# Other places for a memory scan, for some attention units and for late products in a two-layer attention and expert kernel

**Profiler page.** How to read it: one execution, slowest core, us unless ns; L and a number is a source line. 1 busy time by engine, 2 the same in 40 slices (tenths; PEclk the granted TensorE clock), 3 DMA queues, 4 the chain that set the end, 5 groups by cost and what they waited for, 6 DMA issues and landing times.

```text
span 1227.1 us, 19106 instructions
## 1 busy us (share of the span) xinstructions
PE 1117.4 (91%) x7002; PEld 729.6 (59%) x7002; DVE 860.2 (70%) x1903; ACT 773.7 (63%) x1450; POOL 409.9 (33%) x347
## 2 busy tenths in 40 slices
PE   5899998999999998999989999899998999899767
PEld 4664476735767266763668446674576726676246
DVE  8776598656985489664895668965699548965272
ACT  3447684486655866478654777557675586647753
POOL 4222153413343153421524215352244314351042
PEclk9999998999989999999989999999999999999978
DMA  5100200011000110002000020001100010000000
GB/s 211 38 2 16 67 10 2 1 47 53 1 2 10 54 36 1 3 11 74 15 1 3 11 80 10 3 1 37 63 1 2 10 54 29 1 3 11 1 1 9
DMA packets 21572, 30.10 MB, mean 25 GB/s; under 512 B 2628, under 2 KB 17349, under 8 KB 21221
## 3 DMA queue, kind: packets, MB, share of 16 engines
q1 hardware_dynamic: 21480, 28.89, 7.3%
HBM read 20.07 MB, written 8.81 MB: 24 GB/s over the span
## 4 chain that ended last, share of the span: by engine, by line
PE 72%; ACT 15%; DVE 9%; issue 3%; POOL 1%; ACTq 0%; DVEq 0%; POOLq 0%
PE ps_u L621 18%; ACT probs L913 8%; PE ps_u L721 6%; PE ps_u L416 6%; PE ps_s L637 5%; PE ps_u L417 4%; PE ps_u L420 4%; PE ps_s L653 4%; PE ps_m L381 3%; PE ps_y L557 2%; PE ps_y L511 2%; PE ps_m L557 2%; DVE z L1416 2%; PE ps_m L511 2%; DVE smax L1391 2%
## 5 line engine op out<-in xcount | busy, mean ns | idle before, releaser
L1391 DVE TENSOR_REDUCE smax<-ps_s 128x2 f32<-128x1024 f32 x256 | 303.0, 1218 | 60.5 <-PE ps_s L637 59.8
L913 ACT ACTIVATE probs<-ps_s 128x1024 f32<-128x1024 f32 x256 | 245.3, 1023 | 42.6 <-PE ps_s L653 42.1
L621 PEld LDWEIGHTS ps_u<-w_sb,hid 128*128 128x128 f32 x2048 | 243.0, 192 | 38.0 <-ACT hid L897 25.5
L621 PE MATMUL ps_u<-w_sb,hid 128*128 128x128 f32 x2048 | 253.3, 277 | 10.3 <-ACT hid L897 9.8
L897 ACT ACTIVATE hid<-ps_u 128x512 f32<-128x512 f32 x256 | 151.6, 598 | 143.5 <-PE ps_u L420 140.8
L976 POOL TENSOR_TENSOR z<-z,part_y 128x512 f32<-128x512 f32 x96 | 130.9, 1364 | 165.4 <-ACT part_y L881 164.4
L881 ACT ACTIVATE part_y<-ps_u,cw 128x128 f32<-128x128 f32 x384 | 109.7, 370 | 93.7 <-PE ps_u L621 88.5
L721 PE MATMUL ps_u<-probs,v_aug 128*32 128x512 f32 x1024 | 136.4, 604 | 13.2 <-ACT probs L913 7.1
L416 PE MATMUL ps_u<-x_hi,w_hi 128*128 128x512 f32 x256 | 125.3, 490 | 6.2 <-ACT part_y L881 3.6
L637 PE MATMUL ps_s<-k_st,q_st 64*128 64x512 bf16 x512 | 92.4, 396 | 20.1 <-DVE smax L1391 19.9
L417 PE MATMUL ps_u<-x_hi,w_lo 128*128 128x512 f32 x256 | 103.5, 404 | 0.0
(11 more groups left out here) (292 smaller groups left out, 1912.2 us busy)
## 6 DMA issues: line engine op xcount, KB each, us to landing
scr_q<-work SPq DMA_DIRECT2D x8, 384.0 KB, 3.2
scr_k<-work SPq DMA_DIRECT2D x8, 384.0 KB, 2.5
q_st<-scr_q SPq DMA_DIRECT2D x32, 96.0 KB
k_st<-scr_k SPq DMA_DIRECT2D x32, 96.0 KB
x_next<-in_x SPq DMA_DIRECT2D x8, 256.0 KB, 2.7
q_st<-scr_q SPq DMA_DIRECT2D x32, 64.0 KB
k_st<-scr_k SPq DMA_DIRECT2D x32, 64.0 KB
out<-outb SPq DMA_DIRECT2D x8, 256.0 KB, 2.8
```

Of the source, the lines that this page charges most:

```text
L621: i = e.matmul(bank[:, t * P:(t + 1) * P], hid[:, m % RING, t * P:(t + 1) * P], w2_sb[:, m, :], start=c == 0, stop=c == 1)
L913: a(probs[:, v % 2, 2 * pair:2 * pair + 2, :], ps_s[:, 2 * pair:2 * pair + 2, :], ACT.Exp, scale=float(HD) ** -0.5).then_inc(w.p_ok, 1)
L1391: e.tensor_reduce(smax[:, t, first:first + 3:2], ps_s[:, bank:bank + 2, :], AX.X, ALU.max).then_inc(w.max_ok, 1)
```

**Old kernel.**

| what | value |
|---|---|
| median of 3 runs | 1228.13 us (1226.67 to 1231.31) |
| the profiled execution | 1229.21 us, span 1227.1 us |
| PE busy | 1117.4 us (91%), 7002 matmuls |
| DVE busy | 860.2 us (70%) |
| ACT busy | 773.7 us (63%) |
| POOL busy | 409.9 us (33%) |
| mean granted TensorE clock | 0.972 |
| chain that ended last | PE 72%, ACT 15%, DVE 9%, issue 3%, POOL 1% |

**Reference program.**

```python
xn = _layernorm(x)
s = _L0_attn_ref(xn, ...)              # 16 heads of 8, softmax over 512 positions
g = _silu(_L0_ffn_ref(xn, ...))        # two loops over 8 experts with 256 hidden features, dense products
x = x + s * g
xn = _layernorm(x)
s = _L1_attn_ref(xn, ...)              # "phase memory", below
g = _silu(_L1_ffn_ref(xn, ...))        # 8 experts, relu squared, top 2 of a sigmoid router
x = x + s * g

# the phase memory
magnitude = sigmoid(x @ W_mag.T + b_mag) * 5.0
weighted = magnitude * x
mem_r = cumsum(weighted * cos_phi, axis=1)
mem_i = cumsum(weighted * sin_phi, axis=1)
acc_mag = cumsum(magnitude, axis=1)
mr, mi = mem_r / sqrt(acc_mag + 1e-8), mem_i / sqrt(acc_mag + 1e-8)
phi_q = phi + x @ W_q.T + b_q
retrieved_r = mr * cos(phi_q) + mi * sin(phi_q)
retrieved_i = mi * cos(phi_q) - mr * sin(phi_q)
context = concatenate([x * cos_phi, x * sin_phi, retrieved_r, retrieved_i])
h = gelu(layernorm(context) @ W1.T + b1)
out = x + h @ W2.T + b2
```

**Patch.** Only tables change; no instruction is added or removed. In the middle stages the scan of the imaginary memory (`mem_i`) goes from point 17 to point 15 on VectorE, the router ranks from 9 to 11, the gelu input (`ga`) from 26 to 28, seven units (0, 1, 3, 4, 9, 11 and 12) go a point earlier and one goes from 28 to 29, some first products of the second experts, the tanh, the sine pieces and a context product move by one point. The statistics of the next batch go from point 27 to the last point, 34. In the last late stage ScalarE squares the memory at point 15 and no longer at 20, GpSimd rotates at 16 and no longer at 19, VectorE finishes the rotation at 21, before the shares at 22, and no longer at 26, and TensorE sums the columns of the squares at 21 and of the third context part at 23, before the last two expert products at 24, which were at 22 and 23. The first stage has other places for some units, and two pieces of its set-up move.

```diff
--- before.py
+++ after.py
@@ -255,18 +255,18 @@
-        V_AT, MPT_C, NEG_AT, NEXT_AT, EARLY = (1, 2, 19, 27, ())
-        UNIT_AT = (2, 3, 3, 5, 7, 7, 8, 8, 10, 13, 13, 14, 15, 16, 18, 18, 18, 19, 20, 22, 23, 25, 26, 26, 28, 29, 30, 30, 31, 31, 32, 32)
-        PE_AT = dict(back=0, on=1, att=2, yT=5, mag=5, lg=5, ph=7, f=(7, 8, 10, 11, 13, 14, 17, 19), y=(11, 12, 15, 16, 19, 21, 22, 25), stats=26, hidden=(26, 28), gT=(30, 30), mlp=33)
-        PE_LAST = dict(back=0, on=1, att=4, yT=5, mag=5, lg=5, ph=6, f=(7, 8, 9, 11, 13, 14, 17, 19), y=(11, 12, 15, 16, 19, 21, 22, 23), stats=26, hidden=(26, 30), gT=(30, 30), mlp=32, cols=(21, 25, 25, 25), hid=(18, 23, 26, 29))
-        ACT_AT = dict(gate=0, hT=0, yT=4, tg=5, turns=15, sqrt=7, relu=(8, 9, 9, 11, 14, 15, 18, 19), w=(12, 13, 17, 18, 21, 22), squares=18, mix=25, gelu=29, gT=(31, 31))
-        ACT_LAST = dict(gate=0, hT=0, yT=5, tg=5, turns=14, sqrt=7, relu=(6, 8, 8, 10, 11, 14, 17, 18), w=(11, 13, 13, 14, 14, 17), squares=20, mix=28, gelu=29, gT=(30, 31))
-        DVE_AT = dict(sums=0, norm=0, x1=2, yn=3, split=3, sg=5, acc=5, phase=7, residue=9, rank=9, cw2=11, wgt=9, wc=12, mem_r=12, mem_i=17, recip=14, mem=17, rot_a=21, rot_b=22, share=(25, 25), var=26, ga=26, out=32)
-        DVE_LAST = dict(sums=0, norm=0, x1=2, yn=3, split=3, sg=4, acc=4, phase=7, residue=9, rank=9, cw2=10, wgt=8, wc=12, mem_r=12, mem_i=14, recip=13, mem=17, rot_a=19, rot_b=26, share=(22, 22), var=26, ga=28, out=29)
-        POOL_AT = dict(scale=3, xin=5, c0=4, sigmoid=6, c1=5, rot=19, sum01=22, sumsq=21, sum23=22, mixed=(14, 15, 16, 19, 20), var=24, ynb=27)
-        POOL_LAST = dict(scale=3, xin=3, c0=4, sigmoid=5, c1=8, rot=19, sum01=21, sumsq=23, sum23=22, mixed=(14, 15, 16, 17, 18), var=23, ynb=24)
-        UNIT_FIRST = (7, 7, 7, 7, 8, 8, 8, 9, 9, 11, 12, 13, 14, 16, 18, 18, 18, 19, 20, 22, 24, 25, 26, 27, 28, 29, 30, 31, 31, 32, 33, 33)
-        SET_AT = dict(trig=6, v_hi=6, v_lo=9, scale=8, consts=17, rows=19, w1g=22, sin=7)
+        V_AT, MPT_C, NEG_AT, NEXT_AT, EARLY = (1, 2, 19, 34, ())
+        UNIT_AT = (1, 2, 3, 4, 6, 7, 8, 8, 10, 12, 13, 13, 14, 16, 18, 18, 18, 19, 20, 22, 23, 25, 26, 26, 29, 29, 30, 30, 31, 31, 32, 32)
+        PE_AT = dict(back=0, on=1, att=2, yT=5, mag=5, lg=6, ph=7, f=(8, 8, 10, 10, 13, 14, 17, 19), y=(11, 13, 15, 16, 19, 21, 22, 25), stats=26, hidden=(26, 28), gT=(30, 30), mlp=33)
+        PE_LAST = dict(back=0, on=1, att=4, yT=5, mag=5, lg=5, ph=6, f=(7, 8, 9, 11, 13, 14, 17, 19), y=(11, 12, 15, 16, 19, 21, 24, 24), stats=26, hidden=(26, 30), gT=(30, 30), mlp=32, cols=(21, 21, 23, 25), hid=(18, 23, 26, 28))
+        ACT_AT = dict(gate=0, hT=0, yT=4, tg=6, turns=16, sqrt=7, relu=(8, 9, 9, 11, 14, 15, 18, 19), w=(12, 13, 17, 18, 21, 22), squares=18, mix=25, gelu=29, gT=(31, 31))
+        ACT_LAST = dict(gate=0, hT=0, yT=5, tg=5, turns=14, sqrt=6, relu=(6, 8, 8, 10, 11, 14, 17, 18), w=(11, 13, 13, 14, 14, 19), squares=15, mix=28, gelu=29, gT=(30, 31))
+        DVE_AT = dict(sums=0, norm=0, x1=2, yn=3, split=3, sg=5, acc=5, phase=7, residue=9, rank=11, cw2=11, wgt=9, wc=12, mem_r=12, mem_i=15, recip=14, mem=17, rot_a=21, rot_b=22, share=(25, 25), var=26, ga=28, out=32)
+        DVE_LAST = dict(sums=0, norm=0, x1=2, yn=3, split=3, sg=4, acc=4, phase=7, residue=9, rank=9, cw2=10, wgt=8, wc=12, mem_r=12, mem_i=14, recip=13, mem=17, rot_a=19, rot_b=21, share=(22, 22), var=27, ga=28, out=29)
+        POOL_AT = dict(scale=3, xin=5, c0=3, sigmoid=6, c1=5, rot=19, sum01=22, sumsq=21, sum23=22, mixed=(14, 15, 16, 19, 20), var=24, ynb=27)
+        POOL_LAST = dict(scale=3, xin=3, c0=4, sigmoid=5, c1=8, rot=16, sum01=21, sumsq=23, sum23=22, mixed=(14, 15, 17, 18, 19), var=23, ynb=21)
+        UNIT_FIRST = (7, 7, 7, 7, 8, 8, 9, 10, 10, 12, 13, 14, 15, 17, 17, 18, 18, 18, 21, 22, 24, 25, 26, 27, 28, 29, 30, 31, 31, 32, 33, 33)
+        SET_AT = dict(trig=5, v_hi=6, v_lo=9, scale=8, consts=17, rows=19, w1g=20, sin=7)
```

**Effect.** Run time went down by 0.83%.

The changed kernel takes 1217.13 us (median; 1215.63 to 1219.36), the kernel before 1227.8 us in the same comparison. The ratio is 0.9917, 95% interval 0.9903 to 0.9930, so it is 0.8% faster. The profiled execution after took 1216.38 us, with a span of 1214.3 us and a mean granted TensorE clock of 0.969.

What follows compares the result with a forecast made beforehand. TensorE was taken to bound the middle stages, waiting for VectorE between the expert loops. The sum was 1228.1 - 7.7 + 1.4 - 3.0 = 1218.8 us; with 0.8 us for the clock, 1218 us, range 1209 to 1229 us.

Steps and rivals of the forecast that it cites:

- The scan: Middle stages, between the expert loops: split of x starts about 1.1 us earlier, 7.7 us in seven stages; 1.4 us given back.
- The other moves of the middle stages: Middle stages: the moves besides the scan only reorder work behind a TensorE that is full; put at nothing.
- The rival of the forecast: Middle stages, point 16: VectorE over 2 us late for the shares in every stage, 1236 us; chance of slower by over 0.5%: 0.09.
- The last late stage: Last late stage: TensorE sums squares and runs 2.98 us of products while waiting for ScalarE; end about 3 us earlier.
- The clock: Products behind TensorE's wait between the loops: a shorter wait may spare some lower-clock stretches, 0.8 us less.

**Why the time was near the forecast and the reasons were not.**

The forecast was 1218 us, and 1217.13 us was measured, 0.8% below the time before. The total was near by luck: the largest term, the scan, gave nothing, the moves that were put at nothing gave the gain, and the lower clock took a part of it back.

**The main cause.** What made the kernel faster is the moves of the middle stages other than the scan, and the largest of them is one number: unit 24 at point 29 and not 28. A unit is one of 32 pieces of attention scores that stand between the chunks of the expert loops. The kernel with the whole change except the scan took 1216.74 us (ratio 0.9916), as fast as the whole. Unit 24 alone, moved in the kernel before, gave a ratio of 0.9898 (0.9869 to 0.9927). It puts 0.52 us of attention scores in each of seven stages, 3.6 us in sum, into the time in which TensorE waits for ScalarE's gelu with its two table loads. Put back alone in the changed kernel it seems to cost nothing, 1213.59 us (0.9906), but that kernel was granted a higher clock: 0.977 to 0.980 in eight of nine executions, against 0.966 to 0.970 for the whole change. At a mean clock of 0.970, by 0.9 us for each 0.001, the kernel before takes some 1230 us, with unit 24 alone moved 1222 us, with the whole change 1215.5 us, and with only unit 24 put back 1221 us. These are estimates. By them the unit is worth 8 us in the kernel before and 5 us in the changed one, and the other moves together 7 to 9 us. Of the unit's 5 to 8 us the trace shows 3.6 us; why it brings more was not settled.

**Behind the scaling of z only two moves count at full clock.** The stretch from the scaling of z between the loops to the first attention scores takes 53.8 us at full clock with the scan alone moved, 53.6 us with unit 24 alone moved, 53.3 us with the whole change, and again 53.8 us with the whole change except unit 24. So in this stretch all moves besides these two bring nothing at full clock.

With unit 24 alone moved, two of seven had the full clock (53.6 us); in the changed kernel with that unit put back, five of seven (53.8 us). Around the start of the slow products TensorE had waited in the turn between the loops, in the kernel before 1.17 us for the scaled z and 1.89 us for a maximum. The executions of one kernel show the price: 1212.29 us at a mean clock of 0.980 and 1228.54 us at 0.962, 0.9 us for each 0.001. But a higher clock is not what made the changed kernel faster. At the same mean clock of 0.969 to 0.970 the kernel before takes about 1230 us and the changed one 1216 us. The changed kernel runs at the lower end, 0.966 to 0.970 against 0.966 to 0.977 before, and so gives some of its gain back. With the scan put back, the seven stretches had the same clocks as in the kernel before and were still 6.6 us shorter. The Trainium skill, TensorE: Matmul & The Clock Gate, Part 1, says that the array's clock is gated between 1.2 and 2.4 GHz by how busy it has been lately, and that the number of slow matmuls varies between runs of the same kernel. The traces agree: the slow products follow waits of TensorE, and the mean clock of one kernel ran from 0.962 to 0.980. Why one stage gets the full clock and its neighbour with the same instructions does not was not settled.

**The scan: 7.7 us less, with 1.4 us given back ahead of it.** The forecast was that the split of x starts 1.1 us earlier in each of seven stages and that this reaches the time in full. This was the largest term, and it is a step that failed. The split did start 1.23 us earlier after the scaling. Two sizes were wrong. Behind the split the gain was not 1.1 us: the next maximum then waits for its own scores, so TensorE's wait fell by 0.78 us only, from 1.89 to 1.11 us, and at full clock only 0.3 to 0.4 us of it is left at the end of the stretch (53.6 us with unit 24 alone, 53.3 us with the scan and all else). And ahead of the shares the scan costs 1.20 us alone in the kernel before and 0.61 us beside the other moves, not 0.2 us. In the kernel before with the scan alone moved, the shares start 1.25 us later and the time is 1226.09 us, ratio 0.9982. The idle time of 0.94 us that was to absorb the scan stands ahead of a maximum that is ahead of the scan in VectorE's list; a later instruction can't use it. That the scan costs only half beside the other moves has a reason in the traces: it delays the shares by the same 1.25 us there, but without it one sum of squares takes 1.37 us under an addition of GpSimd, and with it 0.74 us.

**The other moves of the middle stages: nothing.** This step failed most. Unit 24 alone gave 1.0%, the moved first products, logits, tanh, sines and ranks 0.4%, while unit 12 alone cost 0.3%. The forecast reasoned that a full TensorE can't gain from another order. It overlooked that in the gelu stretch, ScalarE is the bound and TensorE has room, so that a product moved there is free: ScalarE's step behind it took 4.56 us with and without the product. The 0.4% is in part the clock, as the traced first loop is 0.09 us shorter in each stage, 0.6 us in sum.

**The rival of the forecast,** that VectorE would be late for the shares by over 2 us, was right in kind: with the scan alone moved they are 1.25 us late, which cancels what the scan saves but makes no loss. Its price of 1236 us was set high: 2 us in each of seven stages above the forecast of 1218 us is 1232 us. A real loss came from another side. With unit 12 alone moved the shares start 0.94 us earlier, a sum of squares then meets an addition of GpSimd (1.38 us and not 0.28 us), the lead is gone, all seven stretches behind it have the clock of 0.94, and the kernel takes 1233.96 us.

**The last late stage: 3 us less.** The new order was to let TensorE work while it waits for ScalarE. The traces of before and after agree with the number, 67.64 against 64.65 us, but the median doesn't: with the four old tables put back into the changed kernel the time is 1215.57 us, no more than with the new ones. The clock blurs this. The last 16 context products took 6.40 us in the profiled execution before, 3.70 us in the one after and 3.70 us with the tables put back. The old order took 67.7 us at a granted clock of 0.82 and 61.4 us at 0.87, the new one 64.7 us at 0.78 and 63.7 us at 0.80. So the order may save about what was forecast at a given clock, but it did not make the kernel faster, and which of the two it is stays open.

**The clock: 0.8 us less.** The stretches behind the shorter wait did get somewhat more clock: two of the seven had a higher one than before and one a lower, which is about 2 of the 12.5 us that they lost in the two profiled executions. Over the whole kernel the term had the wrong sign. The mean clock fell from 0.972 to 0.969 in the profiled executions, since the first stage (0.95 and not 0.99) and the end (0.78 and not 0.82) had less.

**The first stage** was forecast at no change. In the traces it is 3.2 us longer, 1.2 us of it ahead of its first value product, where both kernels do the same. Two maxima now stand between its scaling and its split (4.28 us and not 2.61 us). With the old places of this stage put back the median was 1216.47 us, a difference too small to be resolved. Kernels with the old first stage ended it anywhere from 140.2 us (clock 0.99) to 144.4 us (0.94), so the 3.2 us are not shown to come from the order.

What stays open: which of the other moves let the shares start 1.74 us earlier when the scan is left at its place, so that the first loop ends 0.69 us earlier (49.36 us and not 50.05). Unit 12 alone brings the shares 0.94 us (loop end 50.15 us), the moved products, logits, tanh, sines and ranks next to nothing (49.96 us). The statistics of the next batch, the gelu input and the six other units were never moved alone. The granted clock of a kernel seems to depend on the order too, as the ranges of two kernels with one number between them show (0.966 to 0.970, and 0.977 to 0.980 in eight of nine); no run shows how.

**What to carry to other kernels.**

Moving an instruction off the stretch behind a turn is worth what the next bound leaves of it, less what it costs at its new place; idle time ahead of an earlier instruction in the same engine's list is not room for it. Look for the stretch in which the busiest engine waits for another one (here ScalarE's table loads) and put that engine's free-standing work there. Before two traces are subtracted, compare the granted clock of each stretch: here the same code took 3.70 or 6.40 us. Compare medians at the same mean clock too: a unit put back alone looked free, because its kernel was granted 0.977 and more and not 0.968, and at equal clock it cost some 5 us.

**What the runs showed of the hardware.**

**A sum of squares of VectorE stands still under an addition of GpSimd.** With unit 12 alone moved it took 1.38 us while GpSimd added two tiles in SBUF, and 0.28 us when nothing ran beside it. In three kernels with three different starts it ended 0.1 to 0.2 us behind the addition: it took 1.38 us with unit 12 alone moved, 1.37 us with the scan put back and 0.74 us in the changed kernel. In the changed kernel's last stage the rotations of both engines now overlap, and each operation of VectorE there takes over twice its 0.69 us of before:

```profile
1184.24 1.66 POOL L1002 TENSOR_TENSOR probs<-mem,probs 128x512 f32<-128x512 f32 x1 [2.73 <-DVE mem L1336]
...
1184.87 1.58 DVE L1341 TENSOR_TENSOR probs<-mem,probs 128x512 f32<-128x512 f32 x1
...
1186.37 1.76 DVE L1342 TENSOR_TENSOR acc<-mem,probs 128x512 f32<-128x512 f32 x1
```

The Trainium skill, SBUF — State Buffer, Who interferes with whom, says that a VectorE instruction with two inputs in SBUF contends with a GpSimd instruction that reads SBUF, since its second input comes through a read port that both share. By that rule, the traces agree: four operations of VectorE in this stage took 6.73 us (1.58, 1.76, 1.64 and 1.75), and 2.74 us before.

**A change of ScalarE's table costs 1.28 us here, the load alone.** The hidden chunk ends at 672.62 us, the load runs from 672.64 to 673.92 us and gelu starts at 673.93 us. The Trainium skill, ScalarE: Activation LUTs, What ACT_TABLE_LOAD costs, gives 1283 ns for the load, with which the trace agrees, and about 2.66 us for a whole switch with a drain, which this place doesn't show.
